# Cross attention: queries built side by side and doubled by transfers, passes written out, sums in three blocks

## What was changed

- Queries: an item "both" puts heads 0 to 7 on partitions 0 to 63 and heads 8 to 15 on the upper half, by two products side by side, and takes 8 heads, so two items do what four "query" items did. ACT and DVE write the high and low part into a new buffer, and eight transfers of 128 KB for two entries carry them to both halves of the query buffers.
- Sums: behind tiles 4, 8 and 12 (four, four and five tiles) and no longer behind every second tile, with six exponential buffers for four. To make room the turned context has three slots for four and some weights of the first attention share space.
- The items stand at other tiles: rest beside tiles 3 and 5, both at 9 and 11, turn at 12, the context's means and variances at 3 and 7.
- The loops over passes are written out.

```diff
@@ -846,6 +848,8 @@
         self.n = cut(2, HB).rearrange("p (k j c) -> p k j c", k=HB, c=CY)
         self.squares = cut(2 + HB, 1).rearrange("p (j c) -> p j c", c=CY)
         self.parts = cut(3 + HB, 1).bitcast(F16).rearrange("p (v c) -> p v c", c=CY)
+        behind = flat[:, size * (4 + HB):size * (4 + HB) + HS].bitcast(F16).rearrange("p (v b n) -> p v b n", v=2, b=2)
+        self.new_hi, self.new_lo = behind[:, 0, :, :], behind[:, 1, :, :]
         self.ones = sb("ones", [P, TJ])
         self.total = sb("total", [P, TJ])
...
@@ -923,21 +927,24 @@
 
 
     RING, SCORE, SUM = 4, 0, 7
-    HELD = 4
-    SUMS_AFTER = {2: (0, 1), 4: (2, 3), 6: (4, 5), 8: (6, 7), 10: (8, 9), 12: (10, 11, 12)}
+    HELD = 6
+    SUMS_AFTER = {4: (0, 1, 2, 3), 8: (4, 5, 6, 7), 12: (8, 9, 10, 11, 12)}
+    CT = 3
     with ExitStack() as ctx:
         sem = lambda n: ctx.enter_context(nc.semaphore("c_" + n))
         context = w["context"]
         ctx_n, ctx_parts = context.n, context.parts
-        ctx_T = sb("ctx_T", [P, HB, TJ * P], F16)
+        ctx_T = sb("ctx_T", [P, CT, TJ * P], F16)
         q_hi = sb("q_hi", [P, HB, HS], F16)
         q_lo = sb("q_lo", [P, HB, HS], F16)
         part_max = sb("part_max", [P, H // 2, 5])
         neg_max = sb("neg_max", [P, H // 2])
         max_rows = sb("max_rows", [H // 2, P], F16)
+        new_hi, new_lo = context.new_hi, context.new_lo
         expd = sb("expd", [P, HELD, HS])
         ctx_ready, parts_ready, parts_turned = context.ctx_ready, context.parts_ready, context.parts_turned
         ring_filled, ring_done, hi_done = sem("ring_filled"), sem("ring_done"), sem("hi_done")
+        queries_ready, queries_in = sem("queries_ready"), sem("queries_in")
         max_ready, rows_ready, rows_in = sem("max_ready"), sem("rows_ready"), sem("rows_in")
         scored, exp_done, summed, sum_out = sem("scored"), sem("exp_done"), sem("summed"), sem("sum_out")
         den_in, den_inv, inv_in = sem("den_in"), sem("den_inv"), sem("inv_in")
@@ -957,36 +964,38 @@
         LOW, LAST = P * PAIRS, 2 * P * PAIRS
         turn = [("turn", 0), ("turn", 1)]
         query = [("query", k) for k in range(4)]
+        both = [("both", k) for k in range(2)]
         score = []
         for q in range(2):
-            score += [("long", k) for k in range(4 * q, 4 * q + 4)] + [("short", 4 * q), ("short", 4 * q + 2), ("rest", q)]
+            score += [("long", k) for k in range(4 * q, 4 * q + 4)] + [("short", 4 * q), ("short", 4 * q + 2)]
+        rest = [("rest", q) for q in range(2)]
         slots = lambda item: 2 if item[0] in ("long", "short") else 1
         rows = [("rows",)]
 
-        first = turn + query + score[:6] + [("turn2", 0), ("turn2", 1)] + score[6:] + rows
+        first = turn + query + score[:6] + rest[:1] + [("turn2", 0), ("turn2", 1)] + rest[1:] + score[6:] + rows
 
         def schedule(i, last):
 
             ahead1, ahead2 = not (last and i == HB - 1), not (last and i >= HB - 2)
             before, behind = [[] for _ in range(TJ)], [[] for _ in range(TJ)]
             if ahead1:
-                for j, (m, late) in enumerate(((1, 0), (1, 0), (1, 1), (1, 0), (2, 0), (1, 0), (1, 0), (1, 0), (1, 0), (1, 0), (2, 0))):
-                    n = sum(len(t) for t in before + behind)
-                    before[j] += score[n:n + m]
-                    behind[j] += score[n + m:n + m + late]
-                assert sum(len(t) for t in before + behind) == len(score)
+                at = iter(score)
+                for j in (0, 1, 2, 3, 4, 6, 7, 8, 9, 10):
+                    before[j].append(next(at))
+                    if j in (4, 8):
+                        behind[j].append(next(at))
+                before[3] += rest[:1]
+                before[5] += rest[1:]
                 before[11] += rows
             if ahead2:
                 if i % 2 == 0:
-                    behind[10] += turn + query[:1]
-                    before[12] += query[1:3]
-                    behind[12] += query[3:]
-                else:
-                    before[12] += turn
+                    before[9].append(both[0])
+                    before[11].append(both[1])
+                before[12] += turn
             return list(zip(before, behind))
 
         ITEMS = sum(slots(item) for i in range(HB) for step in schedule(i, False) for item in step[0] + step[1])
-        QUERIES, FIRST = 4 * (HB // 2), sum(slots(item) for item in first)
+        QUERIES, FIRST = HB, sum(slots(item) for item in first)
         PASSES = B // HB
 
         class Ring:
@@ -1000,11 +1009,21 @@
                 self.n += slots(item)
                 return n
 
+        def part_of(new, k):
+
+            return new[:, :, 256 * k:256 * k + 256]
+
         def slot_of(x):
             return x % HB
 
-        def held(i, tile):
-            return (tile + 2 * (i % 2)) % HELD
+        def held(x, tile):
+
+            return 2 * ((x * (PAIRS + 1) + tile // 2) % (HELD // 2)) + tile % 2
+
+        def sums_before(x, j):
+
+            t = min(j, TJ - 1) // 2 - HELD // 2
+            return x * TJ + (2 * t + 2 if t >= 0 else 0) if t >= -1 else (x - 1) * TJ + 2 * (t + PAIRS + 1) + 2
 
         with nc.Block() as block:
             @block.sync
@@ -1014,6 +1033,14 @@
                     sp.wait_ge(rows_ready, x + 1)
                     for r in range(2):
                         sp.dma_start(q_hi[CY * r:CY * r + 1, slot, :], max_rows[:, :]).then_inc(rows_in, 16)
+
+                def place_queries(n, slot):
+
+                    sp.wait_ge(queries_ready, n + 1)
+                    for new, q in ((new_hi, q_hi), (new_lo, q_lo)):
+                        for r in range(2):
+                            for u in range(2):
+                                sp.dma_start(q[CY * u:CY * u + CY, slot:slot + 2, 512 * r:512 * r + 512], new[CY * r:CY * r + CY, :, :]).then_inc(queries_in, 16)
 
                 sp.dma_start(w1[:, 0:2, :], a["L0_ffn_shared_w1"].rearrange("(k p) d -> p k d", p=P)).then_inc(ffn_in, 16)
                 sp.dma_start(w1[:, 2:, :], a["L0_ffn_expert_w1"].rearrange("e (k p) d -> p (e k) d", p=P)).then_inc(ffn_in, 16)
@@ -1025,10 +1052,12 @@
                     for i in range(HB):
                         if not (last and i >= HB - 2):
                             context.load(sp, g * HB + (i + 2), slot_of(i + 2))
+                            if i % 2 == 0:
+                                place_queries(g * (HB // 2) + i // 2, slot_of(i + 2))
                         if not (last and i == HB - 1):
                             place_max(g * HB + (i + 1), slot_of(i + 1))
 
-                with sp.Fori(0, PASSES - 1) as g:
+                for g in range(0, PASSES - 1):
                     one_pass(g, False)
 
                 sp.wait_ge(sum_out, EARLY + 1)
@@ -1049,7 +1078,8 @@
                 def one_pass(g, last):
                     for i in range(HB if not last else HB - 2):
 
-                        pool.wait_ge(summed, (g * HB + i) * TJ + HELD)
+                        if g or i:
+                            pool.wait_ge(summed, (g * HB + i) * TJ)
                         context.normalise(pool, g * HB + (i + 2), slot_of(i + 2))
                         context.split(pool, g * HB + (i + 2), slot_of(i + 2))
                         if isinstance(g, int) and g == 0:
@@ -1096,6 +1126,12 @@
                         k = item[1]
                         v = lambda t: t[:, slot:slot + 2, :].rearrange("p b (h s) -> p h b s", h=H)[:, 4 * k:4 * k + 4, :, :]
                         last = nc.vector.tensor_tensor(v(q_lo), bank.rearrange("p (h b s) -> p h b s", h=4, b=2), v(q_hi), ALU.subtract)
+                    elif kind == "both":
+
+                        dve.wait_ge(hi_done, ring.queries + 1)
+                        ring.queries += 1
+                        last = nc.vector.tensor_tensor(part_of(new_lo, item[1]), bank.rearrange("p (b n) -> p b n", b=2),
+                                                       part_of(new_hi, item[1]), ALU.subtract)
                     elif kind == "long":
                         k = item[1]
                         nc.vector.tensor_reduce(part_max[:, k, 0:1], bank, AX.X, ALU.max).then_inc(ring_done, 1)
@@ -1115,6 +1151,9 @@
                     if kind == "rows":
                         dve.wait_ge(ring_done, ring.base + (n + 1))
                         dve.sem_inc(rows_ready, 1)
+                    if kind == "both" and item[1] == 1:
+                        dve.wait_ge(ring_done, ring.base + (n + 1))
+                        dve.sem_inc(queries_ready, 1)
 
                 def maxima(ring, x):
 
@@ -1141,15 +1180,15 @@
                             for item in early + late:
                                 if item[0] == "rows":
                                     take(ring, item, x + 1, slot_of(i + 1))
-                                elif item[0] in ("turn", "query"):
+                                elif item[0] in ("turn", "both"):
```

(63 more changed lines are left out.)

## The computation

```python
def _mha(x, y, wq, wk, wv, ...):
    xn = _ln(x, lnx_g, lnx_b)
    yn = _ln(y, lny_g, lny_b)
    q = jnp.einsum('bsc,hcd->bhsd', xn, wq)
    k = jnp.einsum('btc,hcd->bhtd', yn, wk)
    v = jnp.einsum('btc,hcd->bhtd', yn, wv)
    a = jax.nn.softmax(jnp.einsum('bhsd,bhtd->bhst', q, k) * D ** (-0.5), axis=-1)
    ...
    o = jnp.einsum('bhst,bhtd->bhsd', a, v)
    o = o.transpose(0, 2, 1, 3).reshape(x.shape[0], x.shape[1], H * D)
```

## Where the time went without the edit

| | |
|---|---|
| time, median of 3 runs | 1735.98 us (1735.64 to 1745.05) |
| the profiled execution | 1738.36 us, span 1736.6 us |
| PE busy over the span | 1512.9 us (87%) |
| DVE, ACT, POOL busy | 65%, 40%, 30% |
| PE busy, 600 to 800 us | 191.93 of 200 us |
| granted TensorE clock there | 1.00 |
| PE waiting for "issue" at line 1310, 400 to 1330 us | 8.4 us in 6 places |
| PE waiting for DVE at line 1277 (rest), 400 to 1330 us | 11.9 us in 58 places |
| a transfer of 1024 KB, issue to landing | 8.0 us |
| transfers of 16 KB between buffers, issue to landing | 2.4 us |

### Its profile

The page is one execution under the profiler, slowest core; times in us unless marked ns, Lnnn a source line. Parts: engine busy times, 40 slices in busy tenths (PEclk is TensorE's granted clock), DMA queues, the critical chain, the costliest instruction groups (busy, mean ns, idle before and its releaser), DMA issues. The chain is left out here.

```text
span 1736.6 us, 28078 instructions
## 1 busy us (share of the span) xinstructions
PE 1512.9 (87%) x10425; PEld 727.2 (42%) x10425; DVE 1125.0 (65%) x2190; ACT 701.4 (40%) x839; POOL 522.1 (30%) x419
## 2 busy tenths in 40 slices
PE   4687875499999999999999999999999976889879
PEld 3345544233333333433433333333433343464747
DVE  7767785688657656666666566576575147667574
ACT  1444442044444444444444444444444410432334
POOL 5112223234524324224224234234231013313030
PEclk9898887599999999999999999999999998999899
DMA  6000000200000000000000000000000000000000
GB/s 119 1 1 1 0 1 20 64 11 11 10 21 11 10 21 11 10 21 11 11 20 11 20 11 11 21 11 10 23 10 1 11 7 6 1 1 13 7 0 13
DMA packets 36100, 24.81 MB, mean 14 GB/s; under 512 B 19208, under 2 KB 31120, under 8 KB 35984
## 3 DMA queue, kind: packets, MB, share of 16 engines
q1 hardware_dynamic: 34096, 23.09, 5.3%
q10 hardware_dynamic: 1888, 0.01, 0.1%
HBM read 21.65 MB, written 1.05 MB: 13 GB/s over the span
## 5 line engine op out<-in xcount | busy, mean ns | idle before, releaser
L1223 ACT ACTIVATE cross_expd<-banks 128x1024 f32<-128x1024 f32 x384 | 392.3, 1025 | 382.8 <-PE banks L1310 370.9
L1327 PE MATMUL banks<-cross_expd,keys 128*64 128x512 f32 (+1 forms) x1664 | 399.5, 604 | 5.3 <-PE banks L1259 4.0
L1310 PE MATMUL banks<-cross_q_hi,cross_ctx_T 64*128 64x512 f16 x1536 | 294.7, 380 | 12.8 <-issue 8.4
L1310 PE MATMUL banks<-cross_q_lo,cross_ctx_T 64*128 64x512 f16 x1536 | 292.9, 378 | 0.0
L1101 DVE TENSOR_REDUCE cross_part_max<-banks 128x1 f32<-128x512 f32 x256 | 175.4, 685 | 143.3 <-PE banks L1273 142.9
L882 POOL TENSOR_TENSOR keys<-keys,context_mean 128x832 f32<-128x832 f32 x32 | 51.7, 1616 | 543.0 <-DVE context_mean L910 543.0
L1102 DVE TENSOR_REDUCE cross_part_max<-banks 128x1 f32<-128x512 f32 x256 | 174.1, 680 | 0.0
L1327 PEld LDWEIGHTS banks<-cross_expd,keys 128*64 128x64 f32 (+1 forms) x1664 | 102.9, 136 | 165.0 <-issue 123.1
L1273 PE MATMUL banks<-cross_ctx_T,cross_q_hi 64*128 64x512 f16 (+1 forms) x1024 | 151.1, 333 | 14.9 <-DVE cross_part_max L1101 9.1
L1310 PEld LDWEIGHTS banks<-cross_q_hi,cross_ctx_T 64*128 64x128 f16 x1536 | 74.9, 94 | 184.8 <-issue 118.2
L1106 DVE TENSOR_REDUCE cross_part_max<-banks 128x2 f32<-128x512 f32 x128 | 87.6, 685 | 51.1 <-PE banks L1273 50.7
(11 more groups left out here) (246 smaller groups left out, 2195.0 us busy)
## 6 DMA issues: line engine op xcount, KB each, us to landing
keys<-in_ctx SPq DMA_DIRECT2D x32, 384.0 KB
prep_x<-in_x SPq DMA_DIRECT2D x4, 256.0 KB, 4.4
li_a<-in_L_xattn_a_li_w SPq DMA_DIRECT2D x4, 256.0 KB, 4.4
attended<-in_L_ffn_expert_w SPq DMA_DIRECT2D x1, 1024.0 KB, 8.0
cross_q_hi<-cross_max_rows SPq DMA_DIRECT2D x64, 2.0 KB
fin_x<-in_x SPq DMA_DIRECT2D x4, 256.0 KB, 3.0
out_x<-fin_acc SPq DMA_DIRECT2D x4, 256.0 KB, 2.3
keys<-in_ctx SPq DMA_DIRECT2D x32, 16.2 KB
```

The source lines that it names most:

```text
L1223: act.activation(expd[:, e:e + 2, 512 * (j % 2):512 * (j % 2) + 512], two, ACT.Exp, scale=SCORE_SCALE / QUERY_SCALE).then_inc(exp_done, 1)
L1310: last = nc.tensor.matmul(ps[:, SCORE + 2 * k + r, :], ctx_T[rows, slot_of(i), at:at + P], q[rows, slot_of(i), 512 * half:512 * half + 512 ...
L1327: last = nc.tensor.matmul(ps[CY * half:CY * half + CY, SUM, :], ctx_n[0:m, slot_of(i), j, :], expd[0:m, k, 512 * half:512 * half + 512], s ...
```

## Measured

New time over old: 1.0137, so slower.

| | before | after |
|---|---|---|
| median | 1740.51 us (1735.64 to 1745.45, 4 runs) | 1763.56 us (1760.49 to 1769.65, 4 runs) |
| ratio | | 1.0137, 95% interval 1.0089 to 1.0184 |
| profiled execution, span | 1738.36 us, 1736.6 us | 1763.87 us, 1762.1 us |
| PE busy | 1512.9 us (87%) | 1480.3 us (84%) |

A forecast was written before the change was run, and what follows sets the result against it. TensorE was taken to set the pace, 32.3 us a batch entry, with ACT, DVE and transfers hidden behind it. The sum was 1736 - 70 + 34 + 46 = 1746 us, range 1700 to 1780.

The forecast's parts named there:

- Queries side by side: TensorE's query items, run on two halves of the columns, take half the time: 2.1 us x 15 pairs = 31 us less.
- Three blocks of sums fewer: Each block of sums on TensorE costs some 0.2 us besides its tiles; three fewer an entry save 19 us.
- Passes written out: Writing out the loops over passes gives back the 8.4 us of issue gaps on TensorE.
- The rest items: Moved to other tiles, these items give back most of their 11.9 us of waits on TensorE.
- The transpose of the maxima one tile behind its last item: Without sums between, TensorE's transpose waits some 0.8 us an entry: 25 us added.
- Score tiles in fours faster than DVE's reductions: An item's two reductions need 1.2 us, TensorE is ready after 1.08: 0.3 us an entry, 9 us added.
- The queue: SyncE issues eight query transfers before the next maxima on even entries; TensorE waits 3.1 us on 15 entries, 46 us.
- The slower outcome: If the megabyte itself limits, two more microseconds an even entry: 1776 us; slower by over 1% had chance 0.37.
- The strongest way to the faster side: Issues pipeline well and maxima arrive under the five tiles of sums: 1700 us; faster by over 1% had chance 0.31.

## Looking back

### Why the prediction was right

The main cause of the 23 us is one queue. On every second batch entry SyncE waited for the new queries, issued their eight transfers in 5.3 us, and only then the two small ones with the maxima that the next scores need. TensorE, which sets the pace, stood waiting for them, 48.3 us in all against 3.1 before, and its clock fell to half toward the end of 9 of the 15 stops or right behind them, which took up to another 17.1 us (some 2 of them inside the stops). With the maxima issued first the kernel took 1745.3 us, 18 less; with half of the query transfers issued by ACT besides, 1715.4 us. Eight transfers of 256 bytes at the same place in the kernel before made it 55 us slower, 30 of them in the same wait: their issues took 5.35 us as the large ones did, and the maxima landed as quickly behind them. So the number of issues and not the megabyte was the price.

Point by point. The prediction summed 70 us removed, 34 us of new waits on DVE and 46 us of waits for the late maxima, 10 us more in all, to 1746 us, and gave 1700 to 1780.

- Queries side by side, predicted 31 us less: TensorE's busy time on them fell by 31.9 us. Two products on the two halves of the columns do run together: a record lasts as long as before, 279 ns for 284, and the same number of them takes half the time.
- Three blocks of sums fewer, predicted 19 us: the busy time of the sums fell by 21.2 us.
- Passes written out, predicted 8.4 us: timed alone it gave 14.4 us. The gaps of 8.4 us went, and some 5 us more went at places that had not been counted, behind the turning of the context, where the loop's TensorE waits on counts worked out from the pass number; that this is the cause is read from the source and was not tested.
- The rest items (the maxima products of the last 65 rows), predicted most of 11.9 us: 3.3 us net. They are still held up for 6.4 us, and the queries are now held up for 3.0 us by the same ring of banks. The turned context, which the sum left out, waits 3.0 us more.
- The transpose of the maxima one tile behind its last item, predicted 25 us of new waits: 30.7 us. With sums put back between them that wait was 2.9 us.
- Score tiles in fours faster than DVE's reductions, predicted 9 us: it did not show. TensorE's waits at the maxima products for the long items' reductions are 3.2 us, for 2.8 before. Why it did not come is open; no run was made for it alone.
- The queue, predicted 3.1 us on 15 entries, 46 us: 45.2 us, on the same entries. The eight issues took 0.65 us each where 0.6 had been read from two small ones, and the queries' being ready and the end of the sums lay 4.9 us apart for 4.7, at the entry read.
- What the sum lacked: the clock. TensorE was granted 2.4 GHz nearly throughout the cross attention before (1.7 us lost), and the prediction priced a stop at its own length. Behind a stop of 3.0 us its pairs of matmuls of 512 columns started 0.43 us apart for 3.4 us, at a granted clock of 0.50, that is 1.2 GHz; each such stretch costs 1.7 us, and there were eleven. That adds 17.1 us, some 2 of them inside the stops, where the sum had nothing. The Trainium skill, "TensorE: Matmul & The Clock Gate", section "What's actually happening", gives the same two levels and no level between; this trace agrees.

The step that failed is therefore that one term, left out rather than mis-sized; the mechanism of the loss was as forecast. That the total stayed so near has luck in it. The forecast difference was 10 us and the measured one 23. The clock alone accounts for more than the 13 us between them, because the other misses nearly cancel: 9 us for the score tiles that did not come, 6 us more from the written-out passes and 3 us more from queries and sums on one side, 8.6 us from the rest items, 5.7 us from the transpose and 3.0 us at the turned context on the other. The range was 80 us wide, against a change of 23.

The slower outcome, 1776 us if the megabyte itself limits, is answered by the eight small transfers. The strongest way to the faster side was 1700 us if the maxima arrived under the sums. That did not come with this order of issues; with the order mended they did arrive there, and it took the second queue as well to come to 1715 us, since the queries themselves were then late by 1.8 us an even entry.

### What to carry to other kernels

SyncE issued its transfers in program order, and between buffers each issue cost 0.65 us for 256 bytes as for 128 KB: ask of every small urgent transfer what stands ahead of it on its engine, and count issues before bytes. Put the one with the nearest deadline first, and give the others to an engine that idles there. Where TensorE sets the pace, price a stop of two or three microseconds at its length and the half-clock stretch that may follow: where it did, 2.97 us cost 4.7. And time a part that has no counterpart in the others alone: the written-out passes were worth 14 us by themselves, inside a change that lost 23.

### What the runs showed of the hardware

- An issue of 256 bytes and one of 128 KB, both from buffer to buffer, took SyncE the same time: eight took 5.35 us and 5.22 us. Four on ACT took 2.79 us, at the same time as four on SyncE took 2.90 us. It is not one price for all: the issue of a 384 KB load from memory took 0.44 us, and with the maxima issued first four issues of 128 KB took 3.4 to 4.0 us in 7 of 15 entries and 2.6 us in the others.
- TensorE's clock fell to 0.50 behind some stops of 1.9 to 3.0 us between stretches of dense work, and not behind others of the same length. In the change it came with nine of the 15 stops of 2.9 to 3.7 us, twice for two stretches, from 2 us before the stop's end to 1.2 us behind it; with six of 2.96 to 2.97 us it did not. With the maxima first it followed five of the six stops of 2.1 to 2.8 us and none of the nine of 1.3 to 1.4 us. With two queues a stop of 1.7 us and those of 0.85 to 0.95 us ahead of every transpose left the full clock from 447 to 1349 us. What decides between stops of one length is left open.
- A stretch at half clock lost the same each time, 1.7 us, whatever stop it followed (7 within the first 1390 us with the maxima first, 16 with the eight small transfers).
- Written-out passes cost nothing that shows in the medians: with them alone 1.59 MB of instructions were fetched on the two instruction queues, for 1.71 MB with the loops.
